# A second level of the seven-product scheme on one product of two neighbouring pairs, with one projection buffer and unrolled programs

**Profile.** One profiled execution on the slowest core, in us unless ns is written; L12 is line 12 of the kernel. 1 busy time (PEld: TensorE's weight loads), 2 busy tenths in 40 slices (PEclk: granted clock), 3 DMA queues, 4 the chain that ended last, 5 costly groups with the idle time before them and its releaser, 6 DMA issues.

```text
span 834.9 us, 13745 instructions
## 1 busy us (share of the span) xinstructions
PE 807.9 (97%) x4753; PEld 419.9 (50%) x4756; DVE 696.9 (83%) x1004; ACT 448.7 (54%) x610; POOL 243.4 (29%) x233
## 2 busy tenths in 40 slices
PE   2999999989999999999999999999999999999997
PEld 1444474635555555555555555555555555555553
DVE  6999887998888888888888888888888888888885
ACT  3989658974444444444444444444444444444440
POOL 3777571002222222222222222222222222222220
PEclk9999999999999999999999999999999999999999
DMA  9999930002222222222222222222222323322212
GB/s 347 420 420 421 427 133 1 2 26 103 102 102 101 102 102 101 101 101 101 101 101 101 102 101 101 101 101 101 101 101 101 101 101 101 101 101 101 102 51 100
DMA packets 29090, 110.38 MB, mean 132 GB/s; under 512 B 2920, under 2 KB 3056, under 8 KB 28016
## 3 DMA queue, kind: packets, MB, share of 16 engines
q1 hardware_dynamic: 28896, 109.66, 35.4%
q10 hardware_dynamic: 144, 0.00, 0.0%
HBM read 76.09 MB, written 33.56 MB: 131 GB/s over the span
## 4 chain that ended last, share of the span: by engine, by line
PE 82%; DVE 11%; ACT 3%; issue 1%; DMA 1%; SPq 0%; POOL 0%; DVEq 0%; ACTq 0%; POOLq 0%
PE ps L1273 69%; DVE halves L783 4%; DVE halves L775 4%; PE ps L1248 3%; PE ps L1250 3%; PE ps L1249 3%; PE ps L1196 1%; PE ps L1131 1%; DMA x_most<-in_x_dram 1%; ACT edges_t L654 1%; DVE mean_var L785 1%; ACT weights L642 1%; ACT x_most L529 1%; PE ps L1216 1%; ACT adj_t L635 0%
## 5 line engine op out<-in xcount | busy, mean ns | idle before, releaser
L1273 PE MATMUL ps<-right,left 128*128 128x512 f16 x2688 | 591.0, 379 | 3.2 <-ACT u L629 1.4
L1273 PEld LDWEIGHTS ps<-right,left 128*128 128x128 f16 x2688 | 260.0, 98 | 307.3 <-ACT u L629 2.3
L499 POOL TENSOR_TENSOR h_lo<-h,h_hi 128x1024 f16<-128x1024 f32 x62 | 165.6, 2670 | 514.0 <-ACT h_hi L571 514.0
L611 ACT CAST left<-z 128x512 f16<-128x512 f32 x217 | 125.8, 616 | 185.1 <-DVE z L988 104.8
L1010 DVE TENSOR_TENSOR left<-z,left 128x512 f16<-128x512 f32 x217 | 143.3, 683 | 20.9 <-ACT left L611 20.9
L1035 DVE SCALAR_TENSOR_TENSOR result<-result,bias_sb,x 128x1024 f32<-128x1024 f32 (+1 forms) x65 | 138.0, 2124 | 0.1
L567 ACT ACTIVATE h<-x,norms 128x1024 f32<-128x1024 f32 x62 | 76.9, 1240 | 97.7 <-POOL h_lo L499 97.7
L1248 PE MATMUL ps<-w_hi,h_hi 128*128 128x128 f16 x496 | 86.3, 219 | 0.0
L1249 PE MATMUL ps<-w_lo,h_hi 128*128 128x128 f16 x496 | 86.3, 219 | 0.0
L1250 PE MATMUL ps<-w_hi,h_lo 128*128 128x128 f16 x496 | 86.3, 219 | 0.0
L1131 PE MATMUL ps<-x_most,ident 128*128 128x512 f32 x166 | 74.0, 606 | 12.3 <-ACT x_most L529 12.3
(11 more groups left out here) (152 smaller groups left out, 602.6 us busy)
## 6 DMA issues: line engine op xcount, KB each, us to landing
x<-in_x_dram SPq DMA_DIRECT2D x64, 512.0 KB, 4.1
out_dram<-result SPq DMA_DIRECT2D x63, 512.0 KB, 2.9
x_most<-in_x_dram SPq DMA_DIRECT2D x27, 1024.0 KB, 17.8
x_most<-in_L_gnn_gumbel_dram SPq DMA_DIRECT2D x8, 1024.0 KB, 21.0
x_end<-in_x_dram SPq DMA_DIRECT2D x4, 1024.0 KB, 19.0
x_most<-in_x_dram SPq DMA_DIRECT2D x2, 256.0 KB, 3.2
x_most<-in_x_dram SPq DMA_DIRECT2D x1, 512.0 KB, 4.2
dinv_row<-dinv_dram SPq DMA_DIRECT2D x1, 512.0 KB, 3.5
```

Source lines behind the costliest of these rows:

```text
L499: pool.tensor_tensor(h_lo[:, parity], h[:], h_hi[:, parity], ALU.subtract).then_inc(h_lo_ready, 1)
L611: act.copy(left[:, parity, k, 0], z[:, of]).then_inc(left_hi_ready, 1)
L1273: mm = pe.matmul(bank(BANK[k]), left[:, parity, k, left_part, i * P:i * P + P], right[:, right_half, i, RIGHT[k]], start=(k in OPENS and n ...
```

**Timings so far.**

| | value |
|---|---|
| time, median of 3 runs | 837.03 us (836.8 to 837.25) |
| profiled execution, its own time | 836.71 us |
| its span in the profile | 834.9 us |
| mean granted TensorE clock | 0.998 |
| PE busy | 807.9 us (97%) |
| DVE busy | 696.9 us (83%) |
| ACT busy | 448.7 us (54%) |
| POOL busy | 243.4 us (29%) |
| chain that ended last | PE 82%, DVE 11%, ACT 3% |
| of it the product matmuls (L1273) | 69% |

**Computes.**

```python
h = jnp.maximum(_layernorm(x, axis=-1), 0.0)      # x is (64, 128, 1024): batch, t, node
...                                               # adj, struct and degrees from the mean of h and from gumbel
W = adj * struct
deg = W.sum(axis=0)
dinv = jnp.where(deg > 0, deg ** (-0.5), 0.0)
Wn = dinv[:, None] * W * dinv[None, :]            # 1024 x 1024, one for all batches
xw = jnp.einsum('nbt,to->nbo', xp, weight)        # projection of each batch element
out = jnp.einsum('sd,sbt->dbt', Wn, xw) + bias    # aggregation
return x + transpose(out)
```

**Patch.** Pairs 0 and 1 stay as they were. From pair 2 on, two neighbouring pairs, the even and the odd one, form a couple, and their two `P2` products (`A12` of each pair by `B21`) are done together: `A12` of the two pairs is taken as one 2x2 matrix of blocks of 256 nodes, `B21` as 2x2 blocks of 256x256, and seven products `Q1` to `Q7`, each three passes of two matmuls of 256 columns, take the place of the two `P2`. The four sums of blocks of `B21` are made once; the sums for the left side are made for each couple. `Q1` and `Q2` are in the even pair, the others in the odd one, and `C11` of both pairs is finished in the odd pair. The two projection buffers of PSUM become one; the other holds what the `Q` products need. The loops of VectorE, ScalarE, GpSimd and SyncE are written out, x has 8 buffers in place of 6, and the results 3 in place of 2.

```diff
+COUPLED = (P1, P7, P6, P5, P3, P4)
+Q1, Q2, Q3, Q4, Q5, Q6, Q7 = range(7)
+Q_ORDER = (Q1, Q2, Q6, Q7, Q5, Q4, Q3)
+QS1, QS2, QS3, QS4, QA22 = range(5)
+QT1, QT2, QT3, QT4 = range(4)
+FIRST_COUPLED = 2
+A12_ODD = 8
+ADDS = 5
...
+        left_q = place(r + 16 * ROW, "left_q", [P, 2, 5, W4], F16)
+        z_q = place(r + 18 * ROW, "z_q", [P, 4, W4], F32)
+        u1 = place(r + 19 * ROW, "u1", [P, 2, H], F32)
+        u1_more = place(r + 20 * ROW, "u1_more", [P, H], F32)
+        result = place(r + 21 * ROW, "result", [P, 3, N], F32)
...
-        def y_bank(e):
-            return ps[:, 3 - e]
+        def y_bank(b):
+            return ps[:, 2 if b == 3 else 3]
...
+            def high_sums(p):
+                act.wait_ge(quarter_sums_ready, 4 * couple(p) + 4)
+                act.wait_ge(q_done, all_q(p))
+                act.copy(left_q[:, 0, 0:4], z_q[:]).then_inc(sums_hi_ready, 1)
...
+            def high_a22(p):
+                act.wait_ge(y_ready, (p - 2) * 2 + 1)
+                act.wait_ge(q_done, all_q(p))
+                act.copy(left_q[:, 0, QA22], z[:, a12_place(p), W4:H]).then_inc(a22_hi_ready, 1)
...
+            def keep_u1(p):
+                act.wait_ge(product_done, done_count(p, P1))
+                if p < FIRST_COUPLED:
+                    if p:
+                        act.wait_ge(c11_ready, p)
+                    act.copy(bank(BANK_B), bank(BANK_A)).then_inc(u1_kept, 1)
+                else:
+                    act.wait_ge(q_added, ADDS * couple(p))
+                    act.copy(u1[:, p % 2], bank(BANK_A)).then_inc(u1_kept, 1)
...
+            def add_quarters(p):
+                first, second = (z[:, a12_place(p - 1), w] for w in ACROSS)
+                other, last = (z[:, a12_place(p), w] for w in ACROSS)
+                n = 4 * couple(p)
+                dve.wait_ge(y_ready, (p - 2) * 2 + 1)
+                dve.wait_ge(sums_hi_ready, couple(p))
+                dve.tensor_tensor(z_q[:, QS1], other, last, ALU.add).then_inc(quarter_sums_ready, 1)
+                dve.tensor_tensor(z_q[:, QS3], first, other, ALU.subtract).then_inc(quarter_sums_ready, 1)
+                dve.wait_ge(quarter_sums_ready, n + 1)
+                dve.tensor_tensor(z_q[:, QS2], z_q[:, QS1], first, ALU.subtract).then_inc(quarter_sums_ready, 1)
+                dve.wait_ge(quarter_sums_ready, n + 3)
+                dve.tensor_tensor(z_q[:, QS4], second, z_q[:, QS2], ALU.subtract).then_inc(quarter_sums_ready, 1)
...
+            def low_sums(p):
+                dve.wait_ge(sums_hi_ready, couple(p) + 1)
+                dve.wait_ge(quarter_sums_ready, 4 * couple(p) + 4)
+                dve.tensor_tensor(left_q[:, 1, 0:4], z_q[:], left_q[:, 0, 0:4], ALU.subtract).then_inc(sums_lo_ready, 1)
...
+            def low_a22(p):
+                dve.wait_ge(a22_hi_ready, couple(p) + 1)
+                dve.wait_ge(y_ready, (p - 2) * 2 + 1)
+                dve.tensor_tensor(left_q[:, 1, QA22], z[:, a12_place(p), W4:H], left_q[:, 0, QA22],
+                                  ALU.subtract).then_inc(a22_lo_ready, 1)
...
+            def add_q1(p):
+                dve.wait_ge(q_done, q_count(p, Q1))
+                dve.wait_ge(u1_kept, p + 1)
+                left_, _ = ACROSS
+                dve.tensor_tensor(bank(BANK_B)[:, left_], u1[:, 0, left_], F_BANK[:, left_], ALU.add).then_inc(q_added, 1)
+            def add_q6_q7(p):
+                dve.wait_ge(q_done, q_count(p, Q7))
+                dve.wait_ge(u1_kept, p + 1)
+                left_, right_ = ACROSS
+                dve.tensor_tensor(u1_more[:], u1[:, 1], F_BANK, ALU.add).then_inc(q_added, 1)
+                dve.wait_ge(q_added, ADDS * couple(p) + 2)
+                dve.tensor_tensor(BANK_2[:, left_], u1_more[:, left_], F_BANK[:, right_], ALU.add).then_inc(q_added, 1)
+            def add_q5(p):
+                dve.wait_ge(q_done, q_count(p, Q5))
+                left_, right_ = ACROSS
+                dve.tensor_tensor(bank(BANK_B)[:, right_], u1[:, 0, right_], F_BANK[:, left_],
+                                  ALU.add).then_inc(q_added, 1)
+                dve.tensor_tensor(BANK_2[:, right_], u1_more[:, right_], F_BANK[:, left_], ALU.add).then_inc(q_added, 1)
...
+            def even_pair(p):
+                add_q1(p)
+                seed_e(p)
+                scale_y(2 * p + 2)
+                low_left(p + 1, P1)
+                add_quarters(p + 1)
+                sum_c22(p)
+                scale_y(2 * p + 3)
+                low_a22(p + 1)
+                low_sums(p + 1)
+                add_left(p + 1, S3)
+                first_free(p)
+                scale_c(p, P3, BANK_A, first_slot(p), 1, c12_ready)
+                add_left(p + 1, S1)
+                add_left(p + 1, S2)
+                add_left(p + 1, S4)
+                low_left(p + 1, P7)
+                low_left(p + 1, P6)
+                scale_c(p, P4, BANK_E, 2, 0, c21_ready)
+                low_left(p + 1, P5)
+                low_left(p + 1, P3)
+                low_left(p + 1, P4)
+                add_x(1, p)
+            def odd_pair(p):
+                add_q6_q7(p)
+                seed_e(p)
+                scale_y(2 * p + 2)
+                add_q5(p)
+                low_left(p + 1, P1)
+                low_left(p + 1, P2)
+                sum_c22(p)
+                scale_y(2 * p + 3)
+                add_left(p + 1, S3)
+                add_left(p + 1, S1)
+                add_left(p + 1, S2)
+                add_left(p + 1, S4)
+                first_free(p)
+                scale_c(p, P3, BANK_A, first_slot(p), 1, c12_ready)
+                scale_c11(p - 1)
+                scale_c11(p)
+                low_left(p + 1, P7)
+                add_x(0, p - 1)
+                add_x(0, p)
+                low_left(p + 1, P6)
+                scale_c(p, P4, BANK_E, 2, 0, c21_ready)
+                low_left(p + 1, P5)
+                low_left(p + 1, P3)
+                low_left(p + 1, P4)
+                add_x(1, p)
...
-                elif b > 5:
-                    pe.wait_ge(y_ready, b - 5)
+                if b == 4:
+                    pe.wait_ge(z_next_ready, next_blocks(A12))
+                elif b > 4:
+                    pe.wait_ge(y_ready, b - 4)
...
+            def quarter_product(p, q):
+                out_ = {Q1: F_BANK[:, ACROSS[0]], Q2: bank(BANK_B)[:, ACROSS[0]], Q3: bank(BANK_B)[:, ACROSS[1]],
+                        Q4: BANK_2[:, ACROSS[0]], Q5: F_BANK[:, ACROSS[0]], Q6: F_BANK[:, ACROSS[0]],
+                        Q7: F_BANK[:, ACROSS[1]]}[q]
+                hi, lo = ((left_hi_ready, left_count(p, P2, HI_ORDER)), (left_lo_ready, left_count(p, P2, LO_ORDER))) \
+                    if q in (Q1, Q2) else ((a22_hi_ready, couple(p) + 1), (a22_lo_ready, couple(p) + 1)) if q == Q4 else \
+                    ((sums_hi_ready, couple(p) + 1), (sums_lo_ready, couple(p) + 1))
+                for n, (left_part, right_half) in enumerate((high_high, high_low, low_high)):
+                    if n == 0:
+                        pe.wait_ge(*hi)
+                        if q in (Q4, Q5, Q6, Q7):
+                            pe.wait_ge(right_q_ready, 4)
+                    elif left_part:
+                        pe.wait_ge(*lo)
+                    for i in range(2):
+                        mm = pe.matmul(out_, left_quarter(p, q, left_part)[:, i * P:i * P + P], right_of(q, right_half, i),
+                                       start=(q == Q1 and n == 0 and i == 0), stop=(n == 2 and i == 1),
+                                       skip_group_check=True)
+                mm.then_inc(q_done, 1)
             def before(p, k):
-                if k == P7 and p is 0:
...
+            def even_pair(p):
+                run(p, P1)
+                if p > FIRST_COUPLED:
+                    pe.wait_ge(q_added, ADDS * couple(p))
+                quarter_product(p, Q1)
+                run(p, P7)
+                run(p, P6)
+                project(p * 2 + 2, 0)
+                pe.wait_ge(q_added, ADDS * couple(p) + 1)
+                quarter_product(p, Q2)
+                run(p, P5)
+                project(p * 2 + 3, 1)
+                run(p, P3)
+                run(p, P4)
+            def odd_pair(p, more=True):
+                run(p, P1)
+                quarter_product(p, Q6)
+                quarter_product(p, Q7)
+                run(p, P7)
+                run(p, P6)
+                if more:
+                    project(p * 2 + 2, 0)
+                pe.wait_ge(q_added, ADDS * couple(p) + 3)
+                quarter_product(p, Q5)
+                run(p, P5)
+                if more:
+                    project(p * 2 + 3, 1)
+                pe.wait_ge(q_added, ADDS * couple(p) + 5)
+                quarter_product(p, Q4)
+                quarter_product(p, Q3)
+                run(p, P3)
+                run(p, P4)
```

More of the change, by code:

```diff
@@ L59, in gnn_program @@
     LAST_GROUP = GROUPS - 1
-    XB = 6
+    XB = 8
     PAIRS = B // 2
@@ L63, in gnn_program @@
```

(179 more changed lines are left out.)

272 lines of the change are left out of this document (154 added, 118 removed).

**Effect.** The kernel now needs 2.3% more time.

| | before | after |
|---|---|---|
| time, median | 837.04 us (6 runs) | 855.94 us (6 runs, 855.36 to 857.81) |
| ratio, 95% interval | | 1.023 (1.0217 to 1.0243) |
| span of the profiled execution | 834.9 us | 853.6 us |
| PE busy | 807.9 us (97%) | 801.2 us (94%) |
| DVE busy | 696.9 us (83%) | 791.7 us (93%) |

A forecast was written before the change was run, and what follows sets the result against it. The prediction took TensorE to bound the steady stage: 837.0 us less 9.6 saved over 15 couples, plus 4.6 for stalls and the sums of B21, gave 832.0 us, with a range of 827.0 to 842.0.

The forecast's parts named there:

- The saving of TensorE: Steady stage: a couple drops 24 matmuls of 512 columns (5.18 us) for 42 of 256 (4.54 us), saving 0.64 us.
- the sum without stalls: Whole kernel: 15 couples save 9.6 us of TensorE time, so 837.0 becomes 827.4 us before any stalls are added.
- VectorE's added work: Per couple: nine operations of 256 columns, one of 512, one of 1024, less one low part: about 4.4 us more.
- the strongest way to the other side: Odd pairs: more bias-and-x additions beside GpSimd make VectorE the bound, 1 us lost a couple, 843 us; slower overall 0.28.
- 7.3 us of idle time: VectorE's idle time in a couple before the change, 17.6% of 41.5 us, said to shrink to about 2.3 us.
- stays below TensorE on average: Steady stage: VectorE, with about 2.3 us idle left a couple, would on average remain less loaded than TensorE.
- unevenness: Odd pair takes both C11 results and most added sums; stalls of 0.2 to 0.4 us a couple, about 4 us.
- the late saving of `u2`: Odd pair: P5 follows the projection after only Q5 but waits for u2, saved late; part of the expected stalls.
- the second projection: Odd pair: the single projection buffer must be scaled out before P5 ends; part of the 0.2 to 0.4 us stalls.
- One projection buffer and unrolled programs nearly off the path: Unrolled loops were put off the path; the single projection buffer counted only within stalls of 0.2 to 0.4 us a couple.
- the making of the sums of `B21`: Pair 1: making these sums once was expected to cost about 1 us.

**Why the prediction was wrong.**

The prediction had TensorE save 0.64 us in each of 15 couples of pairs, lose 0.2 to 0.4 us a couple to stalls, and end at 832.0 us. It ended at 855.94 us against 837.04.

The main cause: one stretch of VectorE's queue, in the odd pair, became too long, and TensorE waits on its end once a couple. The stretch runs from the summing of `C22` to the addition of `Q1`. It took 13.7 us before; it takes 18.5 us now, without a gap, and TensorE then stands still for 1.59 us before `Q2`. A couple takes 42.79 us in place of 41.62. Of the 4.8 us that came to the stretch 2.7 are added operations and 1.9 a low part that now runs beside a GpSimd operation and is lengthened by it. With 2 us of work taken out of that stretch the kernel took 830.99 us. With about as much taken out of VectorE's even pair it took 855.95 us, no less than the change.

How long the stretch may be is an estimate from these traces. A couple's other parts take 42.79 - 18.5 = 24.3 us, and TensorE alone needs 41.03 us for a couple (with GpSimd's operation cut short), which leaves 16.7 us for the stretch. The added operations alone would just fit (13.7 + 2.7 = 16.4 us); with the lengthened low part they do not. Both runs without the wait agree (14.8 us with GpSimd's operation cut short, 16.5 us with the odd pair relieved), but no run took away that one lengthening alone.

- The saving of TensorE, right. Predicted was 0.64 us a couple with the weight loads hidden. With GpSimd's operation cut short TensorE never waited, and a couple took 41.03 us, 0.59 us less than before; the kernel took 828.56 us, where the sum without stalls had given 827.4.
- VectorE's added work, 4.4 us a couple by the prediction, was undersized as a whole, though the count of operations was right. Its busy time went from 2 x 17.28 = 34.56 us to 40.74 us, by 6.2 us. About 4.3 of that are the operations, as counted, and 1.9 us are a third operation of the couple that runs beside GpSimd and is stretched: before, it was two bias-and-x additions (3.15 us in place of 1.28); now a low part is hit too. The prediction carried a lengthening of this kind only as the strongest way to the other side, by more bias-and-x additions, with 1 us a couple and 843 us; it was a low part that was hit, and the couple ended 42.79 - 41.03 = 1.76 us above what TensorE needs. A slip stands beside it: 7.3 us of idle time less 4.4 are 2.9 and not 2.3. Nothing in the sum hung on it; 2.05 us were left (42.79 - 40.74).
- The argument that VectorE "stays below TensorE on average", and that unevenness would cost 0.2 to 0.4 us a couple, is the step that failed: the stalls cost 1.76 us a couple. The average did stay below (40.74 us busy a couple, TensorE 41.20), and it was the wrong measure: what counted here is the one stretch at whose end TensorE waits. The prediction saw that the odd pair takes the most work, but did not add up its queue. A sum from the trace of the kernel before was at hand: from `sum_c22` to the end of the last addition a pair had 13.7 us; two scalings of `C11` (1.2), another bias-and-x addition (1.2) and the addition of `Q1` (0.3) make 16.4, and the lengthened low part 18.3, against the 18.5 measured. In the old trace no low part was lengthened, so that term did not stand in its rows.
- The places where stalls were expected, `P5` after the late saving of `u2` and the second projection, showed none. The wait is at `Q2`, on the addition of `Q1`, which the prediction did not name. Moving that one addition ahead of its neighbour changed nothing (855.62 us): the wait went to the odd `P1`.
- One projection buffer and unrolled programs nearly off the path, right: with a single couple left and the rest of the change in place the kernel took 839.65 us against 837.09. About 1.6 us of the 2.6 come from that couple, so these parts and the making of the sums of `B21`, for which alone the prediction had put about 1 us, cost about 1 us together.

GpSimd's part is large. In that stretch of the queue 3.7 of the 18.5 us are VectorE standing beside GpSimd. The Trainium skill, page "SBUF — State Buffer", section "Who interferes with whom", says that a VectorE instruction with two SBUF inputs contends with a GpSimd instruction that reads SBUF, that the ports the two share are an exclusive lock, and that the order of issue decides which of the two blocks. The trace agrees: the low part and the bias-and-x addition, with both inputs in SBUF, grow by 1.8 to 1.9 us beside an operation of 2.1 to 2.4 us, and the fourth GpSimd operation of a couple, beside VectorE operations with an input in PSUM, lengthens none of them (0.70 and 1.22 us, as elsewhere).

**What to carry to other kernels.**

When a change trades work of the bounding engine for work of a second one, add up the second engine's queue between the two points where the first waits for it, for each phase of the period by itself; the mean load over the period can have room while one phase has none. Count in that queue, at their lengthened time, the operations that will run beside a third engine's and be held up by it, and ask which further ones the change will bring there. A test that takes the same amount of work out of two phases tells at once which of them binds: here 855.95 against 830.99 us.

**What the runs showed of the hardware that was not expected.**

A VectorE operation that meets GpSimd pays for GpSimd's length and not for its own. With the last bias-and-x addition of the odd pair cut from 1024 to 64 columns, it still took 2.14 us in that kernel's trace, beside a GpSimd operation of 2.45 us:

```profile
505.64 2.45 POOL L585 TENSOR_TENSOR h_lo<-h,h_hi 128x1024 f16<-128x1024 f32 x1 [2.49 <-ACT h_hi L655]
506.03 2.14 DVE L1228 SCALAR_TENSOR_TENSOR result<-result,bias_sb,x 128x64 f32<-128x64 f32 x1
```

GpSimd pays as well, when VectorE is at it first. In the kernel before, one GpSimd operation of each pair began in the midst of three low parts. It took 3.25 us where its neighbour took 2.13, and the low parts their usual 1.88; only the addition behind them was lengthened, to 3.15 us:

```profile
502.62 1.88 DVE L1010 TENSOR_TENSOR left<-z,left 128x512 f16<-128x512 f32 x3
503.25 3.25 POOL L499 TENSOR_TENSOR h_lo<-h,h_hi 128x1024 f16<-128x1024 f32 x1 [12.74 <-ACT h_hi L571]
...
509.11 2.13 POOL L499 TENSOR_TENSOR h_lo<-h,h_hi 128x1024 f16<-128x1024 f32 x1 [2.62 <-ACT h_hi L571]
```

Matmuls of 256 columns with a weight load each took half the time of those of 512: 12 of them from 502.41 to 503.72 us in the changed kernel are 0.109 us each, against 0.216 us.

```profile
502.41 1.47 PE L1574 MATMUL ps<-right,left_q 128*128 128x256 f16 x12
503.72 7.93 PE L1541 MATMUL ps<-right,left 128*128 128x512 f16 x36
```
